# Retention: rotary products ahead of the state update, and a new order behind the projection

## The edit

On VectorE each step begins with the mask, and the rotary products are formed a tile earlier: those of tile k+2 in step k instead of those of tile k+1, with tile 1's moved ahead of the first step. On TensorE the outputs of tile k-1 and the key product of tile k go behind the projection; the first half of z is turned at the end of step 0, the second half after the scores of step 1. ScalarE follows this order. The values have four buffers instead of three.

```diff
--- before.py
+++ after.py
@@ -232,7 +232,7 @@
                 rA = sb("rA", [P, 2, B, D], F32, retain)
                 rB = sb("rB", [P, 2, B, D], F32, retain)
                 rot = sb("rot", [P, TG, 2, B, D], F32, retain)
-                val = sb("val", [P, TG, B, D], F32, retain)
+                val = sb("val", [P, 4, B, D], F32, retain)
                 qkT = sb("qkT", [P, TG, 4, P], F32, retain)
                 pmat = sb("pmat", [P, TG, B, P], F32, retain)
                 state = sb("state", [P, TG, B, D], F32, retain)
@@ -672,14 +672,13 @@
 
             def turn(g, par, j):
 
-                k = TG * (g - 1) + j + 1
                 if j == 0:
                     pe.wait_ge(S("rz_ready"), g + 1)
+                else:
+                    pe.wait_ge(S("rzt_ready"), 2 * g + 1)
                 if g >= 1:
-                    pe.wait_ge(S("rope_read"), k + 1)
-                    pe.wait_ge(S("val_ready"), k + 1)
-                elif j == 1:
-                    pe.wait_ge(S("rzt_ready"), 1)
+                    pe.wait_ge(S("rope_read"), TG * g)
+                    pe.wait_ge(S("val_ready"), TG * g)
                 z = zz[:, par].rearrange("p (t c n) -> p t c n", t=TG, c=2)
                 for t in range(TG):
                     mm = pe.transpose(ps[:, t, 320:320 + P], z[:, t, j, :], ident[:, :])
@@ -688,10 +687,7 @@
             def project(g, par, t):
 
                 k = TG * g + t
-                if t == 2:
-                    pe.wait_ge(S("rzt_ready"), 2 * g + 3)
-                else:
-                    pe.wait_ge(S("rzt_ready"), 2 * g + 2)
+                pe.wait_ge(S("rzt_ready"), 2 * g + 2)
                 if late(g, 1) or t >= 1:
                     pe.wait_ge(S("rope_read"), k)
                     pe.wait_ge(S("val_ready"), k)
@@ -723,11 +719,12 @@
 
             def turn_x(c):
 
-                k = TG * (NG - 1) + c + 1
                 if c == 0:
                     pe.wait_ge(S("xz_ready"), 1)
-                pe.wait_ge(S("rope_read"), k + 1)
-                pe.wait_ge(S("val_ready"), k + 1)
+                else:
+                    pe.wait_ge(S("rzt_ready"), 2 * NG + 1)
+                pe.wait_ge(S("rope_read"), NT)
+                pe.wait_ge(S("val_ready"), NT)
                 z = zz[:, 0].rearrange("p (k n) -> p k n", n=P)
                 for t in range(TG):
                     mm = pe.transpose(ps[:, t, 320:320 + P], z[:, TG * c + t, :], ident[:, :])
@@ -743,29 +740,22 @@
                 for j in range(2):
                     pe.matmul(ps[:, 4, P * j:P * j + P], qkT[:, t, 2 * j, :], state[:, t, 2 * j:2 * j + 2, :], start=True, stop=False, skip_group_check=True)
                     for b in (2 * j, 2 * j + 1):
-                        mm = pe.matmul(ps[:, 4, D * b:D * b + D], pmat[:, t, b, :], val[:, t, b, :], start=False, stop=True, skip_group_check=True)
+                        mm = pe.matmul(ps[:, 4, D * b:D * b + D], pmat[:, t, b, :], val[:, k % 4, b, :], start=False, stop=True, skip_group_check=True)
                 mm.then_inc(S("ret_mm"), 1)
 
             def key_values(g, t):
                 k = TG * g + t
                 pe.wait_ge(S("val_ready"), k + 1)
                 for pair in range(2):
-                    mm = pe.matmul(ps[:, 4, 256 + P * pair:256 + P * pair + P], rot[:, t, 1, 2 * pair:2 * pair + 2, :].rearrange("p b d -> p (b d)"), val[:, t, 2 * pair:2 * pair + 2, :],
+                    mm = pe.matmul(ps[:, 4, 256 + P * pair:256 + P * pair + P], rot[:, t, 1, 2 * pair:2 * pair + 2, :].rearrange("p b d -> p (b d)"), val[:, k % 4, 2 * pair:2 * pair + 2, :],
                                    start=True, stop=True, skip_group_check=True)
                 mm.then_inc(S("kv_mm"), 1)
 
             def step(g, par, ahead, far):
                 for t in range(TG):
                     scores(g, t)
-                    if late(g, 1) or t >= 1:
-                        outputs(TG * g + t - 1, (t - 1) % TG)
-                    if t < TG - 1 or ahead is not None:
-                        key_values(g, t)
-                    if t < 2:
-                        if ahead is not None:
-                            turn(ahead, 1 - par, t)
-                        else:
-                            turn_x(t)
+                    if t == 1:
+                        other_half(ahead, par, 1)
                     if t < TG - 1 or ahead is not None:
                         turn_qk(g if t < TG - 1 else ahead, (t + 1) % TG)
                     if t == 0:
@@ -774,6 +764,19 @@
                         project(ahead, 1 - par, t - 1)
                     elif t == 1:
                         logits(pe, "x", 0, 0)
+                    if late(g, 1) or t >= 1:
+                        outputs(TG * g + t - 1, (t - 1) % TG)
+                    if t < TG - 1 or ahead is not None:
+                        key_values(g, t)
+                    if t == 0:
+                        other_half(ahead, par, 0)
+
+            def other_half(ahead, par, j):
+
+                if ahead is not None:
+                    turn(ahead, 1 - par, j)
+                else:
+                    turn_x(j)
 
             pe.wait_ge(S("state_zero"), 1)
             for j in range(2):
@@ -1187,13 +1190,15 @@
 
             def step(g, par, ahead, far):
                 for t in range(TG):
-                    if t < TG - 1 or ahead is not None:
-                        rope(g if t < TG - 1 else ahead, par if t < TG - 1 else 1 - par, (t + 1) % TG)
+                    mask(g, t)
                     if t == 0 and late(g, 1) and ahead is not None:
                         ln_norm(v, "r", ahead, 1 - par)
                     if t == 0 and ahead is None:
                         x_norm()
-                    mask(g, t)
+                    if t == 0:
+                        rope(g, par, 2)
+                    elif ahead is not None:
+                        rope(ahead, 1 - par, t - 1)
                     if t == 1 and far is not None:
                         ln_stats(v, "r", far, par)
                     elif t == 1 and ahead is not None:
@@ -1208,6 +1213,7 @@
             v.wait_ge(S("mh_added"), 2 * NG)
             v.memset(state[:, :, :, :], 0.0).then_inc(S("state_zero"), 1)
             rope(0, 0, 0)
+            rope(0, 0, 1)
             steps(v, step)
             v.wait_ge(S("ret_mm"), NT - 1)
             add(NT - 2)
@@ -1395,7 +1401,7 @@
 
             def values(g, t):
                 s.wait_ge(S("rope_read"), TG * g + t + 1)
-                s.activation(val[:, t, :, :], ps[:, 0:4, 4 * D:NQ], ACT.Copy).then_inc(S("val_ready"), 1)
+                s.activation(val[:, (TG * g + t) % 4, :, :], ps[:, 0:4, 4 * D:NQ], ACT.Copy).then_inc(S("val_ready"), 1)
 
             def turned(g, t):
                 s.wait_ge(S("qkT_mm"), TG * g + t + 1)
@@ -1403,20 +1409,26 @@
 
             def step(g, par, ahead, far):
                 for t in range(TG):
-                    if t < 2 and ahead is not None:
-                        evac_r(s, ahead, 1 - par, t)
-                    elif t < 2:
-                        evac_x(t)
+                    if t == 1:
+                        other_half(ahead, par, 1)
                     if t < TG - 1 or ahead is not None:
                         turned(g if t < TG - 1 else ahead, (t + 1) % TG)
                     if t == 0:
                         values(g, 2)
+                        other_half(ahead, par, 0)
                     elif ahead is not None:
                         values(ahead, t - 1)
                     if t == 1 and far is not None:
                         ln_scalar(s, "r", far, par)
                     elif t == 1 and ahead is not None:
                         ln_scalar(s, "x", 0, 0)
+
+            def other_half(ahead, par, j):
+
+                if ahead is not None:
+                    evac_r(s, ahead, 1 - par, j)
+                else:
+                    evac_x(j)
 
             for j in range(2):
                 evac_r(s, 0, 0, j)
```

## The computation

```python
def layernorm(x):
    m = jnp.mean(x, axis=-1, keepdims=True)
    v = jnp.var(x, axis=-1, keepdims=True)
    return (x - m) / jnp.sqrt(v + eps)
...
def _reference_tuple_inner(x, W_Q, W_K, W_V):
    S = x.shape[1]
    D = get_D(GAMMA, S)                      # GAMMA**(n-m) for n >= m, else 0
    Q = xpos_rope(x @ W_Q, downscale=False)
    K = xpos_rope(x @ W_K, downscale=True)
    V = x @ W_V
    ret = jnp.einsum('bnd,bmd->bnm', Q, K) * D[None, :, :]
    out = jnp.einsum('bnm,bmv->bnv', ret, V)
    return (out, ret)
```

## Where the time went without the edit

| what | value |
|---|---|
| time, median of 3 runs | 1097.06 us (1096.83 to 1097.7) |
| the profiled execution's own time | 1097.73 us |
| its span in the profile | 1095.9 us |
| TensorE busy, whole span | 968.8 us (88%) |
| VectorE busy, whole span | 724.8 us (66%) |
| retention stage | about 615.8 to 787 us |
| granted clock of TensorE, 615.8 to 640 us | 0.78 |
| granted clock of TensorE, 640 to 787 us | 1.00 |

### Profiler output for the unedited kernel

One profiled execution on the slowest core, in us unless ns is written; L12 is line 12 of the kernel. 1 busy time (PEld: TensorE's weight loads), 2 busy tenths in 40 slices (PEclk: granted clock), 3 DMA queues, 4 the chain that ended last, 5 costly groups with the idle time before them and its releaser, 6 DMA issues. The chain is left out here.

```text
span 1095.9 us, 18194 instructions
## 1 busy us (share of the span) xinstructions
PE 968.8 (88%) x7254; PEld 572.2 (52%) x7254; DVE 724.8 (66%) x1368; ACT 441.9 (40%) x645; POOL 252.6 (23%) x172
## 2 busy tenths in 40 slices
PE   3859956799999979999997799999959999999996
PEld 0313355477777744445453477777725545554552
DVE  2958787844445476666767388888757776767651
ACT  1010146233333344454454133223236666666663
POOL 1000044144443450000001143444312212221100
PEclk9989989899999999999999699999969999999999
DMA  6949030000000000000000000101055565685663
GB/s 141 216 101 216 19 91 0 2 3 1 1 1 1 1 29 1 1 2 1 1 1 0 1 30 30 30 16 30 1 117 118 120 138 129 140 194 129 147 139 84
DMA packets 39938, 66.32 MB, mean 61 GB/s; under 512 B 28304, under 2 KB 30448, under 8 KB 37936
## 3 DMA queue, kind: packets, MB, share of 16 engines
q1 hardware_dynamic: 39414, 64.59, 26.2%
q10 hardware_dynamic: 378, 0.52, 0.2%
q0 software_dynamic: 64, 0.07, 0.0%
HBM read 59.77 MB, written 5.36 MB: 59 GB/s over the span
## 5 line engine op out<-in xcount | busy, mean ns | idle before, releaser
L427 POOL TENSOR_TENSOR ln_rs<-ln_ve,nhalf 128x12 f32<-128x12 f32 x44 | 100.6, 2288 | 318.0 <-DVE ln_ve L384 219.0
L1367 ACT ACTIVATE hc<-ps 128x768 f32<-128x768 f32 x176 | 133.2, 809 | 86.9 <-PE ps L615 86.7
L615 PE MATMUL ps<-zc,gw1x 64*64 64x384 f32 x1408 | 133.1, 494 | 9.1 <-DVE zc L1088 9.1
L626 PE MATMUL ps<-hc,gw 64*64 64x384 f32 x1408 | 129.6, 484 | 0.0
L1088 DVE SCALAR_TENSOR_TENSOR zc<-ztm,cS 128x768 f32<-128x768 f32 x88 | 98.6, 1146 | 38.7 <-DMA cS<-router_weights 34.9
L1037 DVE TENSOR_TENSOR hc<-hact,ps 128x768 f32<-128x768 f32 x88 | 83.8, 953 | 56.0 <-PE ps L551 34.2
L890 DVE TENSOR_TENSOR zs<-sig,ps 128x768 f32<-128x768 f32 x44 | 41.9, 954 | 84.5 <-PE ps L325 67.7
L1333 ACT ACTIVATE hact<-ps,fb 128x768 f32<-128x768 f32 x88 | 74.5, 898 | 53.4 <-PE ps L541 53.4
L615 PEld LDWEIGHTS ps<-zc,gw1x 64*64 64x64 f32 x1408 | 51.3, 134 | 64.4 <-issue 61.8
L626 PEld LDWEIGHTS ps<-hc,gw 64*64 64x64 f32 x1408 | 52.8, 133 | 56.6 <-issue 52.2
L452 POOL TENSOR_TENSOR lnbuf<-hid,ln_mean 128x768 f32<-128x768 f32 x21 | 31.6, 1505 | 187.5 <-DVE ln_mean L440 187.3
(11 more groups left out here) (240 smaller groups left out, 1727.1 us busy)
## 6 DMA issues: line engine op xcount, KB each, us to landing
cS<-router_weights SPq DMA_DIRECT2D x88, 384.0 KB, 8.6
rowsA<-in_x_rows_dram SPq DMA_DIRECT2D x16, 528.0 KB, 14.8
rowsB<-in_x_rows_dram SPq DMA_DIRECT2D x8, 528.0 KB, 12.8
tabc<-in_tables_dram SPq DMA_DIRECT2D x11, 384.0 KB, 3.0
out_dram<-hid SPq DMA_DIRECT2D x8, 384.0 KB, 10.7
xch<-in_x_dram SPq DMA_DIRECT2D x4, 512.0 KB, 8.5
lnbuf<-in_x_dram SPq DMA_DIRECT2D x2, 1024.0 KB, 27.8
out_dram<-hid SPq DMA_DIRECT2D x4, 256.0 KB, 3.7
```

The source lines that it names most:

```text
L427: p.tensor_tensor(ln_rs[:, par], ln_ve[:, par], nhalf[:, :], ALU.pow).then_inc(S(ph + "rs_ready"), 1)
L615: mm = pe.matmul(ps[half[f], 2 * (u % 2) + h, 0:TW], gw1x[half[h], P * e + 64 * f:P * e + 64 * f + 64], zc[half[h], k, :], start=True, sto ...
L626: mm = pe.matmul(ps[half[h], ZX + r, 0:TW], gw2[half[r], e, :], hc[half[r], u % 4, h, :], start=(e == 0), stop=(e == 7), skip_group_check= ...
L1367: s.activation(hc[:, u % 4], ps[:, b:b + 2, 0:TW], ACT.Relu).then_inc(S("xh_act"), 1)
```

## Timing with the edit

The kernel now needs 5.2% more time.

| kernel | median us | runs | range |
|---|---|---|---|
| before | 1097.38 | 4 | 1096.83 to 1100.88 |
| changed | 1155.51 | 4 | 1152.17 to 1157.57 |

The ratio is 1.0521 with a 95% interval of 1.0497 to 1.0545: 58 us slower. The direction was forecast, the size not: 1138 us was predicted, and 1155.5 lies above the range of 1126 to 1150.

The account below looks back on a forecast made before the run. The prediction took a loop through VectorE, GpSimd and TensorE to bound each group: about 19.7 us, 4.1 more than before. Ten seams gave 41 us more, less about 1 us: 1138 us forecast, range 1126 to 1150 us.

Parts of the forecast that it names:

- The seam: Between groups, GpSimd runs the power, then the sum TensorE needs: 4.1 us more at each of ten seams, 41 us.
- the projection after the wait: On TensorE behind the transposes that need GpSimd's sum, in the loop for a group: 1.3 us.
- the outputs: On TensorE behind the projection, in the loop for a group: 1.3 us.
- The statistics: In the loop for a group, between the first products and the state update: 2.05 us.
- GpSimd's sum behind the power: On GpSimd after the norm's power of 2.35 us, ahead of TensorE's transposes, in the loop for a group: 1.95 us.
- One seam less 1 us: Deduction from the 41 us for ten seams: about 1 us less where no seam lies.
- TensorE's new order as the cause: Follow-up rival, no chance given: outputs and key product no longer fill the wait; old TensorE order would give 1120 to 1140 us.

## Looking back

### Why the prediction was right in direction and too low

**The main cause.** The change makes the rotary products one tile earlier on VectorE and moves outputs and key product on TensorE behind the projection, but leaves GpSimd's order. At each of the ten seams between two groups GpSimd waits for the variance and runs the 2.28 us power ahead of the sum that TensorE needs next. TensorE stood idle for 3.87 us there, and a group grew from 15.58 to 20.68 us. With GpSimd's sums moved one tile earlier as well, and nothing else changed, the kernel took 1117.9 us in place of 1155.5, the seam's wait was 0.56 us, and a group lasted 17.05 us. So 37.6 of the 58 us hang on that one order, the clock's part (below) included: with the sums moved the granted clock was 1.00, with GpSimd's old order 0.89. With the variance ahead of the products instead, the wait fell to 2.7 us and the time to 1136.7 us: a second lever on the same chain.

**The seam was foreseen, and rightly.** The prediction said that power and GpSimd's sum would stand one behind the other and that TensorE, its outputs and key product now behind the projection, would have nothing to fill the gap. It called the tile of that sum tile 0 of the next group; it is tile 1, whose products come in step 2 after the change, while tile 0's sum stands ahead of the power. The places and durations that it added up are those of tile 1, so the amount does not change. It added up 19.7 us for a group, 4.1 more than before, and put 41 us on ten seams, less 1 us (with the 1097 us of before that makes 1137; 1138 was forecast). With the clock held up by 22 transposes in the gap, whose results nothing uses, the kernel took 1139.85 us, 42 us above before, so 1138 was nearly the time without the clock's part. That agreement is partly luck: a steady group was then 19.10 us and not 19.7, so the nine steady ones cost 31.7 us and not 37, while the first and last groups cost about 10 us and not 3.

**The step that failed: the projection after the wait was priced at full clock.** The prediction had 1.3 us for it and 1.3 for the outputs, from a steady stretch of the kernel before, in which TensorE never waited more than 0.62 us. Behind the 3.87 us of idle time the granted clock was 0.58 over 3.05 us, mostly the 1.2 GHz level; the projection took 2.50 us, and the first outputs ran slow too. With the 22 transposes in the gap both stood at full clock, the projection took 1.35 us, and the kernel took 15.7 us less; the prediction was 17.5 us too low. The kernel before held the warning: the first 24 us of its stage stood at 0.78, with this projection behind a wait and this one further on:

```profile
621.09 1.11 PE L710 MATMUL ps<-ident,rot 128*128 128x128 f32 x4 [2.80 <-POOL rot L1461]
622.13 2.50 PE L700 MATMUL ps<-wqk,zt 64*128 64x320 f32 x8
...
627.96 1.35 PE L700 MATMUL ps<-wqk,zt 64*128 64x320 f32 x8
```

The Trainium skill ("TensorE: Matmul & The Clock Gate", section "What's actually happening") says that the throttled clock is the default and that activity releases it. The trace agrees: 0.58 in the 3.05 us behind the idle time, 0.89 in the 3.82 us of unbroken work that follow, and 1.00 in the whole stretch when the gap was filled.

**Terms that missed and partly cancelled.** The statistics took 2.45 us and not 2.05: a mean that takes 0.17 us alone took 0.49 beside the sum on GpSimd. GpSimd's sum behind the power took 1.26 us and not 1.95, because this time the norm on VectorE was the one that was held, for 2.01 us in place of 0.95, and VectorE had the time: it waited 2.40 us for the projection afterwards. The Trainium skill ("SBUF — State Buffer", section "Who interferes with whom") says that a VectorE instruction with two SBUF inputs contends with a GpSimd instruction that reads SBUF, and that the order of issue decides which is held; both traces agree. Before, the norm started first (687.57) and took 0.95 us, and the sum, from 687.73, took 1.91; after, the sum started first (688.82) and took 1.26, and the norm, from 688.88, took 2.01.

**The ends of the stage.** The first three tiles cost 3.4 us more (19.17 in place of 15.80): TensorE waited 2.03 us for the sum of tile 1, with outputs and key product no longer there to fill the time. From tile 30 to 32 it was 8.8 us, one seam and a stretch with a lower granted clock (0.72 from 832 to 850 us). One seam less 1 us had been counted, about 3 us for these 12.2. So of the miss of 17.5 us about half lies in the nine steady groups (45.9 us in place of 37) and half at the ends, and in both the lower clock has a part.

**The rival: TensorE's new order as the cause.** Taking that order out of the change makes it worse. With TensorE's and ScalarE's old order put back, and VectorE's new one kept, the kernel took 1253.5 us in its one run, since outputs waited for a state update that stands behind the products; TensorE's waits for GpSimd's sum were then 3.1 us in the whole stage, so GpSimd's order was not what cost there. With the new order on TensorE and ScalarE alone the kernel took 1262.2 us, with 81.2 us of waits for the sum. Each of the two halves is dearer alone than both together, and together they lose most of their 58 us to the order of the third engine, GpSimd.

**What is left.** With the sums earlier the kernel was still 19.6 us above before. The power now came later than before, as the products push the variance back (it started 1.3 us ahead of the group's first mask, 3.3 us before), and it held the norm, the norm the next products. With the norm behind the products the kernel took 1109.1 us, a further 8.9 us less. Of the last 10.8 us, the 0.6 us by which a group of 16.18 us exceeds 15.58 make about 5, and first and last groups the rest. TensorE's waits in such a group come to 1.40 us, against 1.19 in the kernel before, so they carry only about a third of the 0.6; what carries the rest was not settled. So the gain that the earlier products were to bring did not show in any of the orders tried, though TensorE's waits for the sum were down from 15.1 to 11.7 us.

### What to carry to other kernels

When work is moved one step ahead on one engine, follow the result through every engine between it and its user: each runs its own program order, and a long instruction that waits for something else (here the power) holds whatever stands behind it. Orders of several engines form one pipeline: moving VectorE's alone cost 155 us here, TensorE's with ScalarE's alone 164, all but GpSimd's 58, and all of them, in the best order tried, still 10.8. And if a change makes TensorE idle, price the work behind the gap from rows that follow an idle stretch, not from steady ones.

### What the runs showed of the hardware

- Whether TensorE's clock falls is not a property of the length of one wait alone. With waits of 2.71 and 2.72 us at successive seams the projection behind them took 1.35 and 2.10 us, in alternation over several groups; with 3.87 us of idle time it took 2.33 to 2.51, and with 22 transposes (2.62 us of work) and 1.30 us of idle time it stayed at 1.35.
- More work was faster: those transposes produce nothing that is used, and the kernel with them was 15.7 us faster than the one without (1139.85 against 1155.51 us).
- A 128x12 VectorE instruction of 0.17 us took 0.49 us beside GpSimd's sum, and ended as the sum did (at 701.79, the sum at 701.76).
